# Three projections of the second attention as products of high parts and rests, with the down projection parked in DRAM meanwhile

## The edit

The q, kv and output products of the second attention each become, for each of the four blocks, hi x hi + hi x rest + rest x hi in fp32r. The weights are split once, as the stage fills (ScalarE rounds, VectorE subtracts); the turned h and the attention's output oT are split for each tile. The high parts take the SBUF place of `wd`, the rests go to the place of the weights themselves. So `wd` leaves SBUF: in 16 passes of the expert loop ScalarE's queue stores one of its 16 blocks each (256 KB) into DRAM, and in the last stage SyncE loads it back in four pieces of 1 MB. The cut diff, in which "..." marks what is left out:

```diff
@@ -133,6 +135,7 @@
...
         h_moe = dram("h_moe", [S + P, C + E])
+        wd_park = dram("wd_park", [FT, P, C])
@@ -1149,29 +1152,37 @@
...
             w_read, slots_known, rows_known = psem("m_w_read"), psem("m_slots_known"), psem("m_rows_known")
-            late_in = psem("m_late_in")
+            late_in, wd_done, wd_out = psem("m_late_in"), psem("m_wd_done"), psem("m_wd_out")
...
 
-            def schedule(eng, turn, steps=None, per=0, sure=None):
+            def schedule(eng, turn, sure=None, park=None):
...
                     return (t, t % 2, t // 2) if t >= 0 else None
+
+                def passes(first, last):
+                    with eng.Fori(first, last) as i:
+                        with eng.If(i * 2 + 2 < used):
+                            even(turn, i)
+                            odd(turn, i)
...
                     sure(turn)
-                with eng.Fori(SURE if sure else 1, (SLOTS - 2) // 2) as i:
-                    with eng.If(i * 2 + 2 < used):
-                        if steps:
-                            steps.loop(i - 1, per)
+                if park:
+                    passes(1, PARK)
+                    with eng.Fori(PARK, PARK + FT) as i:
...
                         odd(turn, i)
+                        park(i - PARK)
+                passes(SURE if sure else PARK + FT if park else 1, (SLOTS - 2) // 2)
...
             SURE = 2 * (NT - 1) + 1
-            assert SURE * 2 < E
+            PARK = SURE + 5
+            assert SURE * 2 < E and (PARK + FT) * 2 < PAIRS // P
@@ -1308,7 +1319,12 @@
...
                         nc.scalar.copy(xgT[:, b].rearrange("p k n -> p (k n)"), psum[b][:]).then_inc(xT_out, 1)
-                schedule(act, turn)
+
+                def park(f):
+                    act.wait_ge(wd_done, 1)
+                    act.dma_start(wd_park[bass.ds(f, 1)].rearrange("o p c -> (o p) c"), tile_of(wd, f)).then_inc(wd_out, 16)
+                schedule(act, turn, park=park)
+                act.wait_ge(wd_out, 16 * FT)
@@ -1399,6 +1415,8 @@
...
                     st.end(NT - 1)
+                    st.settle()
+                    dve.sem_inc(wd_done, 1)
@@ -1427,6 +1445,16 @@
...
             bqk_row, bv_row, meta_head, sel, spread = later1.bqk_row, later1.bv_row, later1.meta_head, later1.sel, later1.spread
+            scoped.close()
+
+            def fr(name, *shape):
+                return ph.enter_context(nc.sbuf_tensor(name, [P, *shape], FR))[:]
+
+            wq_hi, wkv_hi, wo_hi = fr("wq_hi", KC, C), fr("wkv_hi", KC, 2 * NKV1 * HD), fr("wo_hi", HP, C)
+            hT_hi, hT_lo, oT_hi, oT_lo = (fr(n, KC, P) for n in ("hT_hi", "hT_lo", "oT_hi", "oT_lo"))
+            ph.enter_context(nc.sbuf_tensor("attn1_gap", [P, FT * C - 2 * KC * C - KC * 2 * NKV1 * HD - 4 * KC * P], F32))
+            early, arena = arena, ph.enter_context(nc.sbuf_tensor("attn1_arena", [P, TAIL], F32))
+            wq_lo, wkv_lo, wo_lo = fr("wq_lo", KC, C), fr("wkv_lo", KC, 2 * NKV1 * HD), fr("wo_lo", HP, C)
@@ -1616,12 +1645,17 @@
...
                             act.wait_ge(kv_mm, p)
-                        copy(hT.rearrange("p k n -> p (k n)"), bb[:]).then_inc(hT_out, 1)
+                        copy(hT_hi.rearrange("p k n -> p (k n)"), bb[:]).then_inc(hT_out, 1)
...
                         copy(qT[:, f % 2].rearrange("p c n -> p (c n)"), ba[:]).then_inc(q_in, 1)
+                    if w is not None:
+                        act.wait_ge(o_out, w + 1)
+                        if w:
+                            act.wait_ge(wo_mm, w)
+                        copy(oT_hi, oT).then_inc(o_hi_out, 1)
@@ -1649,6 +1683,13 @@
...
                         nc.scalar.activation(some, some, ACT.Exp).then_inc(meta_exp, 1)
+                    if f == 0:
+                        for r in range(HP):
+                            copy(wo_hi[:, r], wo[:, r]).then_inc(wo_hi_done, 1)
+                for k in range(KC):
+                    copy(wq_hi[:, k], wq[:, k]).then_inc(w_hi_done, 1)
+                for k in range(0, KC, 2):
+                    copy(wkv_hi[:, k:k + 2], wkv[:, k:k + 2]).then_inc(w_hi_done, 1)
@@ -1672,6 +1713,12 @@
...
                         mm.then_inc(pT_mm, 1)
+
+                def product(bank, x_hi, x_lo, w_hi, w_lo):
+                    for k in range(KC):
+                        for n, (x, w) in enumerate(((x_hi, w_hi), (x_hi, w_lo), (x_lo, w_hi))):
+                            mm = nc.tensor.matmul(bank, x[:, k], w[:, k], start=(k == 0 and n == 0), stop=(k == KC - 1 and n == 2))
+                    return mm
@@ -1707,29 +1754,29 @@
...
                     if p is not None:
-                        pe.wait_ge(hT_out, p + 1)
-                        for k in range(KC):
-                            mm = nc.tensor.matmul(bb[:], hT[:, k], wq[:, k], start=(k == 0), stop=(k == KC - 1))
-                        mm.then_inc(q_mm, 1)
+                        pe.wait_ge(hT_lo_out, p + 1)
+                        if p == 0:
+                            pe.wait_ge(w_lo_done, KC)
+                        product(bb[:], hT_hi, hT_lo, wq_hi, wq_lo).then_inc(q_mm, 1)
...
                         pe.wait_ge(q_rows, p + 1)
-                        for k in range(KC):
-                            mm = nc.tensor.matmul(bb[:, 0:2 * NKV1 * HD], hT[:, k], wkv[:, k], start=(k == 0), stop=(k == KC - 1))
-                        mm.then_inc(kv_mm, 1)
+                        if p == 0:
+                            pe.wait_ge(w_lo_done, KC + KC // 2)
+                        product(bb[:, 0:2 * NKV1 * HD], hT_hi, hT_lo, wkv_hi, wkv_lo).then_inc(kv_mm, 1)
...
                     if w is not None:
-                        pe.wait_ge(o_out, w + 1)
+                        pe.wait_ge(o_lo_out, w + 1)
+                        if w == 0:
+                            pe.wait_ge(wo_lo_done, HP)
                         pe.wait_ge(q_in, f + 1 if f is not None else NT)
-                        for r in range(HP):
-                            mm = nc.tensor.matmul(ba[:], oT[:, r], wo[:, r], start=(r == 0), stop=(r == HP - 1))
-                        mm.then_inc(wo_mm, 1)
+                        product(ba[:], oT_hi, oT_lo, wo_hi, wo_lo).then_inc(wo_mm, 1)
@@ -1861,17 +1908,25 @@
...
 
+                rest = lambda lo, x, hi: nc.vector.tensor_tensor(lo, x, hi.bitcast(F32), ALU.subtract)
+
...
                         if w:
-                            dve.wait_ge(wo_mm, w)
+                            dve.wait_ge(o_hi_out, w)
+                            dve.wait_ge(o_lo_out, w)
...
                         maxima(s, 0)
+                    if p is not None:
+                        dve.wait_ge(hT_out, p + 1)
+                        if p:
+                            dve.wait_ge(kv_mm, p)
+                        rest(hT_lo.rearrange("p k n -> p (k n)"), bb[:], hT_hi.rearrange("p k n -> p (k n)")).then_inc(hT_lo_out, 1)
@@ -1886,6 +1941,15 @@
...
                         nc.vector.tensor_tensor(qk[:, p % 2, 0:NHEAD].rearrange("p h d -> p (h d)"), bb[:], bqk_row[:, 0:C], ALU.add).then_inc(q_rows, 1)
+                    if w is not None:
+                        dve.wait_ge(o_hi_out, w + 1)
+                        if w:
+                            dve.wait_ge(wo_mm, w)
+                        rest(oT_lo, oT, oT_hi).then_inc(o_lo_out, 1)
+                    if f == 0:
+                        dve.wait_ge(wo_hi_done, HP)
+                        for r in range(HP):
+                            rest(wo_lo[:, r], wo[:, r], wo_hi[:, r]).then_inc(wo_lo_done, 1)
@@ -1898,6 +1962,12 @@
...
                         nc.vector.tensor_scalar(h, x_res[:, y], st1[:, 6:7], r1[:, 1:2], ALU.subtract, ALU.mult).then_inc(xhat, 1)
+                    if y == 0:
+                        dve.wait_ge(w_hi_done, KC + KC // 2)
+                        for k in range(KC):
+                            rest(wq_lo[:, k], wq[:, k], wq_hi[:, k]).then_inc(w_lo_done, 1)
+                        for k in range(0, KC, 2):
+                            rest(wkv_lo[:, k:k + 2], wkv[:, k:k + 2], wkv_hi[:, k:k + 2]).then_inc(w_lo_done, 1)
@@ -2000,6 +2068,9 @@
...
                     sp.dma_start(raw[:, r], a["ffn_up"][r]).then_inc(w_in[r], 16)
+                for r in range(FT // WDG):
+                    some = slice(r * WDG, (r + 1) * WDG)
+                    sp.dma_start(wd[:, some], wd_park[some].rearrange("f p c -> p f c")).then_inc(wd_in[r], 16)
@@ -2140,6 +2211,7 @@
...
                         if first(g):
+                            act.wait_ge(wd_in[f // WDG], 16)
```

More of the change, by code:

```diff
@@ L36 @@
 SLOTS = PAIRS // P + E
+FR = mybir.dt.float32r
 RING = 4
@@ L62 @@
 EARLY = 3
+WDG = 4
 WMB = 3
@@ L1450, in adaln_two_layers @@
             rb = free[:, C:2 * C]
-            hT = free[:, 2 * C:3 * C].rearrange("p (k n) -> p k n", k=KC)
             rot = free[:, 3 * C:3 * C + NQK * HD].rearrange("p (h d) -> p h d", h=NQK)
@@ L1467, in adaln_two_layers @@
```

(13 more changed lines are left out.)

## The computation

```python
def _L1_attn_ref(x, Wq, bq, Wkv, bkv, Wo, bo):   # 16 heads of 32, 4 key heads, window 128, 16 meta keys
    q = (x @ Wq + bq).reshape(B, S, N_HEADS, hd).transpose(0, 2, 1, 3)
    kv = (x @ Wkv + bkv).reshape(B, S, 2, N_KV_HEADS, hd)
...
    q = apply_rope(q, pos)
    k = apply_rope(k, pos)
...
    return y @ Wo + bo

def _L1_ffn_ref(input, SU_ug, SU_dp, Wscale_ug, Wscale_dp, W_up, W_gate, W_down):
    x = fwht(x * SU_ug) / SCALE
    x_up = x @ W_up.T * (Wscale_ug[:INTER] * SCALE)
    x_gate = x @ W_gate.T * (Wscale_ug[INTER:] * SCALE)
    x = jax.nn.silu(x_gate) * x_up
    x = fwht(x * SU_dp) / SCALE
    x = x @ W_down.T * (Wscale_dp * SCALE)
...
h = _layernorm(x, axis=-1) * (1 + ca) + sa
x = x + ga * _L1_attn_ref(h, L1_attn_Wq, L1_attn_bq, L1_attn_Wkv, L1_attn_bkv, L1_attn_Wo, L1_attn_bo)
h = _layernorm(x, axis=-1) * (1 + cb) + sb
x = x + gb * _L1_ffn_ref(h, ...)
```

## The kernel as it stood

| | |
|---|---|
| median of 3 runs | 2155.86 us |
| profiled execution | 2150.72 us, span 2148.9 us, mean granted clock 0.969 |
| PE busy | 1997.5 us (93%) |
| PE weight loads | 1312.9 us (61%) |
| DVE busy | 1003.2 us (47%) |
| ACT busy | 742.4 us (35%) |
| POOL busy | 733.3 us (34%) |
| DMA | 258.55 MB, mean 120 GB/s |
| last output product of the second attention starts | 1580.11 us |
| first product of the feed-forward stage starts | 1590.93 us |

### Its profile

One profiled execution on the slowest core, in us unless ns is written; L12 is line 12 of the kernel. 1 busy time (PEld: TensorE's weight loads), 2 busy tenths in 40 slices (PEclk: granted clock), 3 DMA queues, 4 the chain that ended last, 5 costly groups with the idle time before them and its releaser, 6 DMA issues. The chain is left out here.

```text
span 2148.9 us, 38660 instructions
## 1 busy us (share of the span) xinstructions
PE 1997.5 (93%) x11187; PEld 1312.9 (61%) x11189; DVE 1003.2 (47%) x3238; ACT 742.4 (35%) x1747; POOL 733.3 (34%) x668
## 2 busy tenths in 40 slices
PE   7898867999999999999998489999889999999998
PEld 4666544555555555555554256666558878788786
DVE  3577667333566222222222366676544443443432
ACT  1233226222222222222222167777743322232222
POOL 1344300455555555555554454544401011011000
PEclk9999889999999999999999689999999999999999
DMA  9113441798878788888887210100011221121220
GB/s 331 46 65 105 156 145 59 182 232 199 195 175 214 178 200 217 204 224 195 213 221 160 78 40 26 34 4 4 31 50 59 69 75 63 59 78 59 78 69 20
DMA packets 107160, 258.55 MB, mean 120 GB/s; under 512 B 25520, under 2 KB 29232, under 8 KB 106928
## 3 DMA queue, kind: packets, MB, share of 16 engines
q1 hardware_dynamic: 64496, 160.69, 23.0%
q0 software_dynamic: 35552, 88.63, 20.3%
q10 hardware_dynamic: 7008, 7.87, 1.1%
HBM read 196.55 MB, written 59.54 MB: 119 GB/s over the span
## 5 line engine op out<-in xcount | busy, mean ns | idle before, releaser
L1269 PE MATMUL bank<-arena 128*128 x1272 | 440.0, 489 | 1.7 <-ACT arena L1310 0.9
L1222 POOL DMA_INDIRECT x_sum<-route,arena x158 | 254.5, 1611 | 183.6 <-DVE route L1386 146.6
L1269 PEld LDWEIGHTS bank<-arena 128*128 128x128 f32 x1272 | 229.8, 191 | 132.9 <-issue 7.0
L1286 PE MATMUL bank<-arena 96*128 x632 | 298.7, 595 | 3.1 <-issue 2.7
L1233 POOL DMA_INDIRECT arena<-h_moe,arena x158 | 156.1, 988 | 221.6 <-DVE arena L1380 214.7
L1373 DVE SCALAR_TENSOR_TENSOR arena<-arena,bank 128x192 f32<-128x192 f32 x159 | 66.0, 415 | 304.8 <-ACT arena L1305 304.8
L2038 PE MATMUL bank<-x_hi,w_hi 128*128 128x512 f32 x512 | 201.4, 393 | 6.0 <-DVE x_lo L2167 6.0
L2038 PE MATMUL bank<-x_lo,w_hi 128*128 128x512 f32 x512 | 203.2, 397 | 0.0
L2038 PE MATMUL bank<-x_hi,w_lo 128*128 128x512 f32 x512 | 202.1, 395 | 0.0
L1305 ACT ACTIVATE arena<-bank 128x192 f32<-128x192 f32 x159 | 52.8, 332 | 359.2 <-PE bank L1269 359.2
L1286 PEld LDWEIGHTS bank<-arena 96*128 96x128 f32 x632 | 107.3, 190 | 82.1 <-issue 81.8
(11 more groups left out here) (345 smaller groups left out, 3492.9 us busy)
## 6 DMA issues: line engine op xcount, KB each, us to landing
arena<-in_moe_up SPq DMA_DIRECT2D x64, 768.0 KB, 6.1
ffn_arena<-in_ffn_up SPq DMA_DIRECT2D x61, 512.0 KB, 3.3
arena<-in_moe_down SPq DMA_DIRECT2D x64, 384.0 KB, 7.5
arena<-in_L_wmod SPq DMA_DIRECT2D x12, 1024.0 KB, 6.6
x_sum<-route SPq DMA_DIRECT2D x18, 256.0 KB, 3.1
x_res<-in_L_attn_x SPq DMA_DIRECT2D x1, 4096.0 KB, 25.8
h_moe<-arena SPq DMA_DIRECT2D x16, 256.0 KB, 2.1
x_sum<-x_res SPq DMA_DIRECT2D x16, 256.0 KB, 2.5
```

The costliest lines, as they stand in the source:

```text
L1222: nc.gpsimd.indirect_dma_start(out=x_sum[b], out_offset=bass.IndirectOffsetOnAxis(ap=st_dst[:, b], axis=0), in_=y[:, b], in_offset=None, c ...
L1269: mm = nc.tensor.matmul(psum[2 + b][:, 0:2 * FI], xgT[:, b, k], up_ring[:, bass.ds((e % RING) * UPW + k * 2 * FI, 2 * FI)], start=(k == 0) ...
L1286: mm = nc.tensor.matmul(psum[6 + b][:], hiddenT[:, b, n], down_ring[:, bass.ds((e % RING) * DOWNW + n * C, C)], start=(n == 0), stop=(n == 1))
```

## A guess before measuring

The second attention was taken as bound by TensorE, in a tight order with VectorE. Steady tiles near zero (minus 3 to plus 5 us), about 2 for the fill, 1 for the last tile: together plus 3, 2159 us, likely 2143 to 2173.

## Measured

The kernel now needs 0.54% more time.

The changed kernel takes 2166.32 us (median of 5 runs, 2165.97 to 2171.49) beside 2155.86 us before in the same measurement: 1.0054 times, 95% interval 1.0033 to 1.0075. It is slower by half a per cent. The profiled execution has a span of 2164.5 us, 15.6 more than the one of before (2148.9).

The account below looks back on a forecast made before the run.

Parts of the forecast that it names:

- steady turns: Second attention, each tile: savings and later starts sum to minus 0.2 to plus 0.3 us, likeliest near zero over 16 tiles.
- fill: Start of the second attention's pipeline: splitting the weights adds about 2 us, mostly beside other waits.
- tail: Last tile of the second attention: adds 1 us.
- parking: Moving 4 MB out and back: the queues have room, so it costs nothing.
- the rest of oT: Ahead of maxima 1 in each tile: another 0.69 us on VectorE, moving scores of group 2 0.7 us later.
- the shorter products: Second attention, each tile: twelve split matmuls take 0.7 us off the q product and 0.7 off the output product.
- The late q product: Second attention, each tile: the rest of h must be formed first, so the q product starts about 1.0 us later.
- The kv product: Second attention, each tile: 1.9 us before, twelve 256-column matmuls cost 1.4 to 2.8 us; 2.2 taken, plus 0.3.
- the danger: Kv product held by twelve weight loads at 2.8 us: 13 us lost in all, 2173 us; slower had chance 0.36.
- The prediction's way to be faster: Kv product near 1.4 us: 16 x 0.9 us come off, giving 2145 us with the fill; faster had chance 0.24.
- The load back: Last stage: the 4 MB come back while the first products run, at no cost.
- no change: Outcome for the whole kernel's time, given chance 0.40, against 0.24 faster and 0.36 slower.

## Looking back

### Why the prediction held in the steady turns and missed in fill, tail and parking

**The main cause.** The change makes the kernel 0.54% slower because what TensorE gains in the second attention is given back, tile by tile, by the subtractions that VectorE must make first, and three one-time costs come on top. The gain is real: with the extra work of ScalarE and VectorE kept but fp32 products, a steady tile takes 22.26 us; with the split products 20.96, 1.3 us less. The loss is as large: with the split products kept and only the rests of h and oT left out, a tile takes 19.65 us, again 1.3 us less, and the whole kernel 2136.7 us (0.9916 of the kernel before). The kernel before took 20.95 us a tile. The two cancel, and three costs stay: the fill of the pipeline (+4.8 us, of which 3.6 go when the weights' rests are left out), its end (+2.9, where TensorE's granted clock fell to 0.75), less 1.4 us gained ahead of the first tile, and the stores in the expert stage (about +3, from the sum over 35 tiles; the round trip of the down projection alone, with the projections as before, measured 1.0011, interval 0.9999 to 1.0023). These come to 9 us, beside 11.6 by the ratio, whose interval is 7 to 16. The expert stage of the profiled execution grew by 7 us, but five other kernels with the same stores showed it at 794.1 to 798.5 us, three of them within 0.5 us of the 794.2 before. So the 3 us of the stores are no larger than the stage's own spread, and the rest of those 7 us is that spread. The 2.1 us ahead of the first expert tile are not explained: six other kernels reach it at 375.0 to 378.4 us, before 374.3.

**Steady turns: near zero, right, but from sizes that were too large on both sides.** The prediction said that the q product would start about 1.0 us later for want of the rest of h, that the rest of oT would push the maxima and with them the scores of group 2 back by 0.7 us, and that the shorter products would return as much: minus 0.2 to plus 0.3 us a tile. Measured was 0.0. The late q product was sized right: 0.95 us, the difference that leaving out the rests of h and oT makes. The rest of oT costs 0.33 us and not 0.7. TensorE stands for 0.70 us ahead of those scores, but 0.37 of it stays when no rest is made, as VectorE's maxima come no sooner there. The loss is thus 1.3 us a tile where 1.7 were forecast. The gain is 1.3 us too: the q and the output product shrink by 0.57 and 0.59 us (3.53 to 2.96, 3.44 to 2.85) where 0.7 each were forecast, and the two sets of transposes ahead of the kv and the output product are followed 0.08 us sooner each (0.93 to 0.85), which stood in no sum. That the loss and the gain were both taken too large, so that the errors nearly cancel, is luck.

**The kv product: sized wrong, without consequence.** Taken at 2.2 us, with 2.8 as the danger (the 0.3 us more that 2.2 means a tile were not counted in the sum of minus 0.2 to plus 0.3), it takes 1.4 from its first start to its last: the split matmuls of 256 columns start every 0.12 us, half of the 0.23 us of 512 columns, so the weight loads do not hold them. The prediction's way to be faster hung on just this and did not come about. It set this 1.4, a time between starts, against 1.9 us before, which runs to the end of the last record; by one measure it is 1.67 against 1.89, a saving of 0.2 us and not 0.5. And it counted only the late rest of h as a loss and left out the rest of oT, which it had itself named before. Nor do the 0.2 us reach the step: VectorE's maxima end the wait of the scores of group 2, and even without any rest these scores start 2.03 us after the kv product does, against 1.95 before.

**The fill: the step that failed.** It was put at 2 us, "mostly beside other waits", by counting the durations of the subtractions; it came to 4.8. Their place in VectorE's order was not followed. The four for the output weights stand ahead of the normalisation of the third tile and wait there 5.03 us for ScalarE, which in turn comes to its rounding only after its copies of that turn. The step to the third tile grew from 16.4 to 20.4 us. Without the weights' rests it is 17.1, and the fill as a whole 71.8 us (75.4 with them, 70.6 before) at almost the same granted clock, 0.72 against 0.71, so the clock did not make these 3.6 us. The other 1.2 us are open; the clock had been 0.80 before. Moving this split one turn earlier brought it to 17.2 but lengthened the step before from 15.4 to 17.6, so the place of the work was exchanged for another wait.

**The tail: 1 us forecast, 2.9 measured, and the missing term is the clock.** The last output product can hide nothing: TensorE starts it 1.44 us after oT is complete at 1591.41, having waited for ScalarE's rounding and VectorE's subtraction (before, 0.06 us after). And it runs at a lower clock. Timeline of the changed kernel:

```profile
1591.45 0.62 ACT L1658 CAST oT_hi<-mod 128x512 fp32r<-128x512 f32 x1 [4.72 <-DVE mod L1920]
1592.10 0.69 DVE L1911 TENSOR_TENSOR oT_lo<-mod,oT_hi 128x512 fp32r<-128x512 f32 x1 [0.68 <-ACT oT_hi L1658]
...
1592.85 0.57 PE L1720 MATMUL bank<-wo_hi,oT_hi 128*128 128x512 f32 x1 [2.32 <-DVE oT_lo L1911]
...
1597.06 0.40 PE L1720 MATMUL bank<-wo_hi,oT_lo 128*128 128x512 f32 x1
...
1599.55 5.37 PE L2124 MATMUL bank<-route,had 128*128 128x512 f32 x8 [2.09 <-PEq L1442]
```

The same stretch with the rests of h and oT left out, twelve output matmuls too:

```profile
1565.78 0.50 PE L1720 MATMUL bank<-wo_hi,oT_hi 128*128 128x512 f32 x1 [1.98 <-ACT oT_hi L1658]
...
1568.44 0.40 PE L1720 MATMUL bank<-wo_hi,oT_hi 128*128 128x512 f32 x1
1570.94 3.67 PE L2113 MATMUL bank<-route,had 128*128 128x512 f32 x8 [2.10 <-PEq L1442]
```

In the changed kernel the first matmuls of the product start 0.43 us apart where they are 0.23 apart in the steady turns, and the transforms that follow take 5.37 us where they took 3.67 before. The granted clock from 1586 to 1606 is 0.75 on average, so half of the stretch ran at 1.2 GHz; before, the same stretch had 1.00. The clock had fallen by 1586, where 16 matmuls took 3.43 us that take 1.92 in the steady turns, after TensorE had stood idle several times for 0.8 to 3.4 us, as it had before the change as well (0.7 to 3.2 us). The Trainium skill ("TensorE: Matmul & The Clock Gate", the section "Wait — 56ns, not 53.3ns?") gives 426.7 ns from start to start for 512 columns at the lower level; by that rule, the trace agrees with its 0.43 us.

What the clock costs can be read from these two kernels. From the start of the last output product to the first product of the feed-forward stage both run the same number of matmuls of the same shapes; this takes 13.47 us at a granted 0.75 in the changed kernel and 10.23 us at 1.00 with the rests left out. That is 3.2 us for the clock, more than the 2.9 by which the end grew: at the full clock it would have come to about 88.9 us, an estimate, against 89.3 before, as the shorter products pay for the rounding and the rest here too. Why the clock falls there is open. It did in four kernels that split the products and form the rests of h and oT (0.75 in each), and it did not before, with the round trip alone, or with these rests left out (1.00).

**Parking: forecast as free, about 3 us.** The queues were said to have room. Their mean share was 0.84 in the stretch of the stores and rose to 0.88, and six times TensorE waited for a late gather, 2.7 us in sum; what made up the rest is open. Six kernels with full stores exceeded the undisturbed pace by 3.1 to 7.3 us in this stretch, the one with stores of a sixteenth of the bytes by 1.0 and the kernel before by 1.6. The load back was free, as forecast: the feed-forward stage took 558.2 us, before 558.0.

The time of 2166 us lay inside the range of 2143 to 2173, but 7 us over the forecast value of 2159, and the outcome given the highest chance, no change (0.40), did not come: the interval of the ratio, 1.0033 to 1.0075, lies above 1.

### What to carry to other kernels

Where one engine's work gets shorter at the price of new work on another that stands ahead of it, sum both along the loop in which they release each other, not by busy times: here 1.3 us off TensorE's products and 1.3 us of waiting for VectorE in the same loop left the step where it was. Measure both sides of a saving the same way, from start to start or to the end of the last record, not one with the other. Follow one-time work into its exact place in each engine's order and ask what stands behind it; ten subtractions in a fill that looked idle cost 3.6 us, most of it because four of them stood ahead of the normalisation of the next tile (a step of 20.4 us, 17.1 without them).

### What was not expected of the hardware

- A split fp32r matmul of 256 columns issues every 0.12 us and one of 512 every 0.23 us, although the weight load is recorded with 0.19 us at both widths: a load's recorded time did not bound the pace.
- An fp32 product of four blocks of 512 columns takes 3.53 us from its start to the next work, its split into twelve 2.96: 0.84 of it. The Trainium skill ("FP8 and Floating Point Precision", the section "TensorE Precision Notes") puts true fp32 at four passes; four passes of 512 columns at 2.4 GHz would be 0.853 us a block, an estimate from the page's four passes, and the trace agrees, as the records of the q product, two a block, start 0.43 us apart (0.86 a block).
- The same last output product and transforms took 13.47 us at a granted clock of 0.75 and 10.23 us at 1.00: at the end of a stage the clock alone moved 3.2 us.
- At the end of the attention the clock fell in some kernels and not in others after the same idle stretch: after 2.85 us of idle TensorE it stayed at 1.00 in the changed kernel and went to 0.66 over 10 us in the one with the output weights split earlier, whose end of the attention took 3.6 us more.
